# Layer 1's attention with three projection banks, per-head exponentials and the routing of its experts inside the tile loop

**Trace summary.** How to read it: one execution, slowest core, us unless ns; L and a number is a source line. 1 busy time by engine, 2 the same in 40 slices (tenths; PEclk the granted TensorE clock), 3 DMA queues, 4 the chain that set the end, 5 groups by cost and what they waited for, 6 DMA issues and landing times. The chain is left out here.

```text
span 2168.5 us, 32499 instructions
## 1 busy us (share of the span) xinstructions
PE 1760.0 (81%) x11092; PEld 1254.3 (58%) x11092; DVE 1315.1 (61%) x3022; ACT 653.7 (30%) x1452; POOL 670.7 (31%) x770
## 2 busy tenths in 40 slices
PE   3888874877999999998399477777659889999986
PEld 2445544654666565666365244444536689999975
DVE  1788874345666666666333589988623465565653
ACT  1334330333343334332033233333113322222211
POOL 2566546014343433332500345443420111100000
PEclk9888875898999999999599688888579999999986
DMA  9200014333000000000222400000422210000001
GB/s 367 91 4 6 4 40 155 110 102 95 18 12 15 18 18 12 6 7 20 93 89 82 151 19 18 14 19 2 143 85 88 71 31 24 25 22 13 11 3 39
DMA packets 101364, 116.34 MB, mean 54 GB/s; under 512 B 19402, under 2 KB 92500, under 8 KB 99156
## 3 DMA queue, kind: packets, MB, share of 16 engines
q1 hardware_dynamic: 88192, 70.99, 10.6%
q0 software_dynamic: 9216, 25.18, 3.6%
q10 hardware_dynamic: 3796, 18.09, 2.1%
HBM read 66.51 MB, written 47.71 MB: 53 GB/s over the span
## 5 line engine op out<-in xcount | busy, mean ns | idle before, releaser
L791 POOL DMA_INDIRECT drawn_rows<-expert_rows,slots_i x96 | 93.7, 976 | 383.6 <-DMA expert_rows<-qk_all 224.7
L1696 PE MATMUL bank_s<-qk_all,o_all 128*64 128x512 f32 x384 | 146.7, 900 | 70.9 <-DVE E L1948 51.2
L759 DVE SCALAR_TENSOR_TENSOR E<-E,bank_p 128x128 f32<-128x128 f32 (+2 forms) x117 | 40.9, 349 | 243.6 <-ACT E L727 243.6
L678 PE MATMUL bank_p<-ffn_w,E 128*128 x468 | 175.1, 498 | 4.9 <-DVE qn L764 3.5
L1636 POOL TENSOR_TENSOR qk_all<-o_all,head_mask 128x512 f32<-128x512 f32 (+1 forms) x64 | 112.9, 1784 | 132.9 <-ACT o_all L1800 98.1
L1202 POOL TENSOR_TENSOR rnorm<-ssq_e,minus_half 128x4 f32<-128x4 f32 x128 | 133.0, 1039 | 10.0
L1214 DVE TENSOR_REDUCE ssq<-stage 128x4 f32<-128x512 f32 x128 | 87.8, 686 | 64.9 <-ACT stage L1143 57.0
L1028 PE MATMUL bank_p<-attn_w,xcT 128*128 128x512 f32 x256 | 123.9, 607 | 0.6 <-ACT xcT L1136 0.6
L1345 PE MATMUL bank_p<-xcT,attn_w 128*128 128x128 f32 x1024 | 123.0, 279 | 1.2 <-ACT xcT L1421 1.2
L1345 PEld LDWEIGHTS bank_p<-xcT,attn_w 128*128 128x128 f32 x1024 | 119.5, 194 | 3.6 <-ACT xcT L1421 1.8
L213 POOL TENSOR_TENSOR var<-mv,ln_eps 128x1 f32<-128x1 f32 x64 | 17.5, 273 | 335.2 <-DVE mv L195 335.1
(11 more groups left out here) (328 smaller groups left out, 4001.6 us busy)
## 6 DMA issues: line engine op xcount, KB each, us to landing
expert_rows<-ffn_w ACTq DMA_DIRECT2D x1, 17280.0 KB, 46.7
PT<-expert_rows SPq DMA_DIRECT2D x117, 128.0 KB, 2.0
expert_rows<-qk_all SPq DMA_DIRECT2D x117, 128.0 KB, 1.7
c_tok<-in_ctx_dram SPq DMA_DIRECT2D x64, 64.0 KB, 1.9
attn_w<-in_L_xattn_Wq_dram SPq DMA_DIRECT2D x2, 2048.0 KB, 8.1
attn_w<-in_L_xattn_Wo_dram SPq DMA_DIRECT2D x2, 2048.0 KB, 15.2
ffn_w<-in_L_ffn_Wd_dram SPq DMA_DIRECT2D x3, 1024.0 KB, 11.9
ffn_w<-in_L_ffn_wi_dram SPq DMA_DIRECT2D x4, 512.0 KB, 27.5
```

Of the source, the lines that this page charges most:

```text
L678: mm = pe.matmul(bank_p[j % 2][:, 0:2 * hid], rowsT[:, j % 2, k, :], wgu[k][:, e, :], start=(k == 0), stop=(k == KC - 1))
L791: pool.indirect_dma_start(drawn_rows[:, i % DRAWN, n, :], None, scratch, bass.IndirectOffsetOnAxis(slots_i[:, i // GROUP, n, i % GROUP:i % ...
L1696: mm = pe.matmul(bank_s[g % 2][rows, :], qkT_n[:, f, rows], kb[:, f, b, h0:h0 + 8, :], start=True, stop=True)
```

**Old kernel.**

- time before, median of 3 runs: 2168.83 us (2168.03 to 2169.87)
- profiled execution, its own time: 2170.22 us
- profiled execution, span: 2168.5 us
- granted TensorE clock, mean: 0.884
- PE busy: 1760.0 us (81%)
- DVE, ACT, POOL busy: 1315.1, 653.7, 670.7 us
- layer 1's attention: first and last start of its projections: 490.9 and 991.6 us
- routing of layer 1, from the last sum of the attention to the first expert block: 1014.5 to 1078.5 us
- PE busy between 1014 and 1096 us, at a granted clock of 0.60: 43.52 of 82 us

**Task.**

```python
# layer 1, attention: 16 heads of 128; 32 pairs of 64 queries and 64 keys
q = rmsnorm((hidden_states @ Wq).reshape(B, Sq, H, D), gq)
k = rmsnorm((encoder_hidden_states @ Wk).reshape(B, Skv, H, D), gk)
scores = jnp.einsum('bqhd,bkhd->bhqk', q, k) * scale
attn = jax.nn.softmax(scores, axis=-1)
out = jnp.einsum('bhqk,bkhd->bqhd', attn, v).reshape(B, Sq, H * D) @ Wo
...
# layer 1, experts: the best 2 of 8 for each token
topk_w, topk_idx = jax.lax.top_k(softmax(x @ Wr), K)
out = sum over the two of topk_w * ((silu(x @ Wg) * (x @ Wu)) @ Wd)
...
x = x + jnp.tanh(g_xattn[1]) * _L1_xattn_ref(_layernorm(x), ctx_1024, ...)
x = x + jnp.tanh(g_ffn[1]) * _L1_ffn_ref(_layernorm(x), ...)
```

**Modification.** Layer 1's attention is written anew. Its projections go round a ring of three PSUM banks, and everything that is turned (x, heads, the routing's rows) goes through one bank, in a fixed order. The softmax's subtraction and sum on VectorE go: ScalarE takes the exponential of each head by itself (16 operations a tile in place of 2), with the negated maximum as bias, and sums as it goes. The squares stay as they are, four heads in one ScalarE operation, summed by VectorE. The values are multiplied with 64 rows of context on each half of the partitions, without the rows of zeros, and the two halves write to different banks; layer 3's attention gets the same. The routing of layer 1's experts is done tile by tile inside the attention loop, up to two tiles behind, with its scatters on GpSimd; the separate routing block runs for the other layers alone. There are two scratches in DRAM, used by turns, and both are cleared at the start. In all expert parts the stores are issued by GpSimd in place of SyncE, and in layer 1 the load of the next weights is issued by ScalarE.

In the diff below most removed lines are left out too.

```diff
...
+                for one in scratch:
+                    act.dma_start(one.rearrange("(p r) d -> p (r d)", p=P).rearrange("p (a b) -> p a b", b=ZEROS),
+                                  ffn_w[:, 8192:8192 + ZEROS].unsqueeze(1).broadcast_to([P, 10, ZEROS]))\
+                        .then_inc(scratch_cleared, 16)
...
+            def pool_deviation(pool, i):
+                pool.wait_ge(sem(aggr), at(aggr, i, 1))
+                pool.tensor_tensor(small(i, 9, 1), small(i, 7, 1), ln_eps[:, :], ALU.add).then_inc(sem(var), 1)
+                pool.wait_ge(sem(var), at(var, i, 1))
+                pool.tensor_tensor(small(i, 8, 1), small(i, 9, 1), minus_half[:, 0:1], ALU.pow).then_inc(sem(rstd), 1)
...
+            def pe_turn(pe, i, bank):
+                pe.wait_ge(sem(applied), at(applied, i, 1))
+                for k in range(KC):
+                    mm = pe.transpose(bank[:, k * P:(k + 1) * P], xn_r[:, i % XR, k * P:(k + 1) * P], ident[:, :])
+                return mm
...
+            def pe_logits(pe, i, bank):
+                if i == 0:
+                    pe.wait_ge(weights_in[key], nw)
+                for k in range(KC):
+                    mm = pe.matmul(bank[:, 0:EXPERTS], xT_r[:, i % 2, k, :], wr[:, k, :], start=(k == 0), stop=(k == KC - 1))
+                return mm.then_inc(sem(logits), 1)
...
+            def dve_choose(dve, i, bank, taken, count):
+                lg, top, top_i = small(i, 16, EXPERTS), small(i, 24, EXPERTS), small(i, 32, EXPERTS).bitcast(U32)
+                pick, chose = small(i, 48, 2, EXPERTS), small(i, 64, EXPERTS)
+                dve.wait_ge(sem(logits), at(logits, i, 1))
+                dve.tensor_copy(lg, bank[:, 0:EXPERTS]).then_inc(taken, 1)
+                dve.wait_ge(taken, count)
+                dve.max(top, lg).then_inc(sem(maxed), 1)
+                dve.wait_ge(sem(maxed), at(maxed, i, 1))
+                dve.max_index(top_i, top, lg).then_inc(sem(indexed), 1)
+                dve.tensor_tensor(leads_all[:, i:i + 1], top[:, 0:1], top[:, 1:2], ALU.subtract).then_inc(sem(leads_taken), 1)
+                dve.wait_ge(sem(indexed), at(indexed, i, 1))
+                dve.tensor_tensor(pick, iota8[:, :].unsqueeze(1).broadcast_to([P, 2, EXPERTS]),
+                                  top_i[:, 0:2].unsqueeze(2).broadcast_to([P, 2, EXPERTS]), ALU.is_equal)\
+                    .then_inc(sem(picked), 1)
+                dve.wait_ge(sem(picked), at(picked, i, 1))
+                dve.tensor_tensor(chose, pick[:, 0, :], pick[:, 1, :], ALU.add).then_inc(sem(chosen), 1)
+                dve.wait_ge(sem(chosen), at(chosen, i, 1))
+                dve.tensor_tensor(carried[:, i + 1, :], carried[:, i, :], chose, ALU.add).then_inc(sem(carried_on), 1)
...
+            def pe_rank(pe, i, bank):
+                pe.wait_ge(sem(chosen), at(chosen, i, 1))
+                pe.matmul(bank[:, 0:EXPERTS], earlier[:, :], small(i, 64, EXPERTS), start=True, stop=False)
+                return pe.matmul(bank[:, 0:EXPERTS], ones[:, :], carried[:, i, :], start=False, stop=True).then_inc(sem(ranked), 1)
...
+            def dve_place(dve, i, bank, taken, count):
+                prod, slot = small(i, 72, 2, EXPERTS), small(i, 88, 2)
+                dve.wait_ge(sem(ranked), at(ranked, i, 1))
+                dve.tensor_tensor(prod, small(i, 48, 2, EXPERTS), bank[:, 0:EXPERTS].unsqueeze(1)
+                                  .broadcast_to([P, 2, EXPERTS]), ALU.mult).then_inc(taken, 1)
+                dve.wait_ge(taken, count)
+                dve.tensor_reduce(slot, prod, AX, ALU.add).then_inc(sem(placed), 1)
+                dve.wait_ge(sem(placed), at(placed, i, 1))
+                dve.tensor_copy(slots_i[:, :, i], slot).then_inc(sem(slotted), 1)
...
+            def pool_scatter(pool, i, n):
+                pool.wait_ge(sem(slotted), at(slotted, i, 1))
+                pool.indirect_dma_start(scratch[layer % 2], bass.IndirectOffsetOnAxis(slots_i[:, n, i:i + 1].bitcast(U32), 0),
+                                        xn_r[:, i % XR, :], None).then_inc(scattered[i % XR], 16)
...
+                @block.gpsimd
+                def _(pool):
                     def store_rows(j):
+                        r = pool.value_load(block_row[0:1, j:j + 1], min_val=0, max_val=SCRATCH_BLOCKS - 1)
+                        pool.wait_ge(sem(kept), at(kept, j, 1))
+                        pool.dma_start(scratch_blocks[layer % 2][r], rows_out[:, j % RING, :]).then_inc(rows_stored[j % RING], 16)
                     for j in range(NB):
                         store_rows(j)
...
+                    if layer == 1:
+                        load_next(act, key)
...
+            turn_order, job_order = [("x", 0)], []
+            for i in range(TILES):
+                turn_order += [("qk", i, j) for j in range(6)] + ([("x", i + 1)] if i + 1 < TILES else [])
+                turn_order += [("route", i - 1)] * (i >= 1) + [("qk", i, 6), ("qk", i, 7)]
+                job_order += [("qk", i, 0), ("qk", i, 1)] + [("logits", i - 2)] * (i >= 2) + [("qk", i, j) for j in range(2, 5)]
+                job_order += [("rank", i - 2)] * (i >= 2) + [("qk", i, j) for j in range(5, jobs)]
+            turn_order += [("route", TILES - 1)]
+            job_order += [(n, i) for i in (TILES - 2, TILES - 1) for n in ("logits", "rank")]
+            turn_no, job_no = ({k: n for n, k in enumerate(order)} for order in (turn_order, job_order))
+            turn_done, turn_free = (S(n, len(turn_order), 1) for n in ("turns_done", "turns_copied"))
+            proj, job_free = S("projected", jobs), S("jobs_taken", len(job_order), 1)
+            turn_bank = bank_t[0]
+            ring = [bank_p[0], bank_p[1], bank_t[1]]
+            def job_bank(k):
+                return ring[job_no[k] % 3]
...
                     def turn(i, j):
+                        pe.wait_ge(sem(job_free), at(job_free, 0, job_no["qk", i, j] + 1))
+                        turn_free_for(("qk", i, j))
                         for h in range(4):
+                            mm = pe.transpose(turn_bank[:, h * P:(h + 1) * P], qn[:, j % 2, h * P:(h + 1) * P], ident[:, :])
+                        mm.then_inc(sem(turn_done), 1)
...
+                    def values(i, g):
+                        pe.wait_ge(sem(pT), at(pT, i, g + 1))
+                        if g == 0:
+                            pe.wait_ge(sem(s["ce"][i % 2]), at(s["ce"][i % 2], i // 2, 32))
+                        for b in range(2):
+                            for a in range(2):
+                                half = slice(a * SEQ, (a + 1) * SEQ)
+                                mm = pe.matmul(values_bank(g, a)[:, b * 256:(b + 1) * 256], c_rows[i % 2][half, b, :],
+                                               PT[half, g, :, b * SEQ:(b + 1) * SEQ], start=True, stop=True)
                         mm.then_inc(sem(pv), 1)
...
+                    turn_x(0)
+                    for i in range(TILES):
+                        back = i >= 1
                         project(i, 0)
                         project(i, 1)
+                        if back:
                             sum_heads(i - 1, 0)
+                        if i >= 2:
+                            route_logits(i - 2)
+                        project(i, 2)
                         turn(i, 0)
+                        if back:
+                            turn_probs(i - 1, 1)
+                        project(i, 3)
                         turn(i, 1)
+                        if back:
                             sum_heads(i - 1, 1)
+                            values(i - 1, 1)
+                        project(i, 4)
                         turn(i, 2)
                         turn(i, 3)
+                        if i >= 2:
+                            route_rank(i - 2)
                         project(i, 5)
+                        if back:
+                            sum_heads(i - 1, 2)
                         score(i, 0)
+                        project(i, 6)
                         turn(i, 4)
                         turn(i, 5)
+                        if back:
+                            sum_heads(i - 1, 3)
                         project(i, 7)
+                        if i + 1 < TILES:
+                            turn_x(i + 1)
+                        turn_probs(i, 0)
+                        if back:
+                            route_turn(i - 1)
                         turn(i, 6)
                         turn(i, 7)
+                        values(i, 0)
                         score(i, 1)
...
                     def exps(i, g):
+                        act.wait_ge(sem(smx), at(smx, i, g + 1))
+                        for h in range(8):
+                            ins = act.activation(E[:, g, h, :], bank_s[g][:, h * SEQ:(h + 1) * SEQ], ACT.Exp,
+                                                 bias=smax[:, g, 0, h:h + 1], accum_out=ssum[:, g, 0, h:h + 1])
+                        ins.then_inc(sem(ex), 1)
...
```

(111 more changed lines are left out.)

462 lines of the change are left out of this document (250 added, 212 removed).

**Forecast.** TensorE was taken to bound both attention loops, and a chain of GpSimd scatters the routing between them. Terms of -47 - 25 + 12 + 4 = -56 us gave about 2113 us; the prediction was 2112 us, range 2070 to 2155.

**Effect.** Change in run time: +5.4%.

The changed kernel takes 2286.97 us (median of 4 runs, 2285.05 to 2289.82) against 2169.07 us before (median of 4 runs): 1.0545 times the time before, 95% interval 1.0527 to 1.0563. It is 118 us slower, where a gain of 57 us was forecast. The granted clock falls from 0.884 to 0.861 over the span.

A forecast was written before the change was run, and what follows sets the result against it.

The forecast's parts named there:

- The routing's chain behind the attention shrinks by 47 us.: Between layer 1's last attention sum and first expert block, the 64 us shrink to a last-tile tail; about 47 us go.
- The values' halves run side by side.: In both attention loops, partition halves working together halve the values' time: 1.7 us a tile, 27 us over 16 tiles each.
- the 25 us counted for layer 3: Layer 3's attention loop, where TensorE has no idle time, was to gain 25 us from the values' halves.
- Layer 1's loop loses 12 us.: Layer 1's attention loop takes on 42 us of routing, against 27 us from values and some TensorE idle time: +12 us.
- The third bank takes waits away and the single bank gives some back.: In layer 1's loop, the third bank removes part of TensorE's 2 us idle a tile; the single turning bank returns some.
- The second clearing and the moved transfers cost 4 us.: Clearing a second scratch and moving transfers to other engines may cost 4 us.
- The strongest way to slower.: Single-bank waits add 64 us and halves don't overlap, losing 52 us of savings: 2229 us; chance of slower overall 0.09.

**Why the prediction was wrong.**

The main cause of the slowdown is the loop of layer 1's attention, which went from 30.7 to 40.0 us a tile (140 us in all), for the most part because the routing was put where TensorE waits for it. With the routing taken out of the loop and run as a block of its own again, a tile took 34.0 us; with the routing left in and only moved to later places in the written orders, 34.9 us, and the kernel took 2212.0 us in place of 2287.0. The second cause is the second clearing at the start, 43.5 us: issued in the middle of the first attention instead (tile 5 of 16, counted from 0), it cost nothing that shows, and the kernel took 2248.1 us.

- *The routing's chain behind the attention shrinks by 47 us.* Right: 64.0 us became 19.0, 45 less.
- *The values' halves run side by side.* The mechanism was right: the halves start within 0.01 us of each other, a pair every 0.21 us, so that a matmul of both halves (two passes) takes 0.43 us where each half took that before. The Trainium skill, in "TensorEngine Tiling (Array Packing)", Restrictions and Gotchas, has row tiles write to different PSUM banks; the change does so, and the trace agrees. The size was wrong. Of the 25 us counted for layer 3, 6.6 came in its attention loop and 3.4 in the whole layer: TensorE's busy time in the loop fell by 16.5 us only, and TensorE, which had had next to no idle time there, now waited 9.8 us for VectorE's copies of the values. The same page, under Performance Considerations, warns that tiling speeds up TensorE but not the copies out of PSUM; the trace agrees, with that wait. In layer 1 no run takes the halves apart.
- *Layer 1's loop loses 12 us.* This term failed: it lost 140. I priced the routing by TensorE's work, 2.6 us a tile. With the routing TensorE's busy time did grow by 2.2 us a tile, but 3.8 us of idle time came with it. Even of the 2.2 a part is the lower clock: with the routing in later places the same matmuls added 0.9 us, and no idle time. TensorE takes its work in a written order, so each step of the routing that is not ready holds up everything behind it: the turned rows waited for VectorE (20.3 us in 15 tiles), the logits took a slot of the ring and the next projection then waited for a scaling (30.7 us), and the routing's layer norm stood ahead of the next tile's (18.3 us, 9.0 without the routing).
- *The third bank takes waits away and the single bank gives some back.* About even with the routing out: one bank for turned data and a ring of three for projections took 34.0 us a tile, and so did two and two. With the routing in the loop the first was better by 30 us, one swap on VectorE included.
- *The per-head exponentials were not priced at all.* One head took ScalarE 0.33 us and a read of the accumulator 0.22 us more, 2.3 us for eight heads where one operation took 0.63. With the routing out and two banks for turned data, going back to the single exponential made a tile 2.0 us shorter, 34.0 to 32.0. With the routing in the loop it was worth 0.6 us in one run: the waits for the routing's rows and for a bank to project into fell by 28 us in 15 tiles, but the wait for the probabilities grew by 11.5 and TensorE's busy time by 6.9.
- *The second clearing and the moved transfers cost 4 us.* This term failed too: the clearing cost 43.5. I had not priced the queue that it slows. SyncE had four loads of weights to issue ahead of the third context tile; sharing with two clearings they took it 63.6 us in place of 31.3, the tile's load was issued only after them, and the tile was turned 41 us later than before. The Trainium skill, in "DMA: Bandwidth & Descriptors", Queues, rings and completion order, says that each transfer engine goes round its queues packet by packet; the trace agrees in so far as the weights on one queue slowed when the clearing on another doubled.
- *The strongest way to slower.* It named the single turning bank and halves that don't overlap. Neither was the main cause. The copies out of the single bank did hold TensorE, for 2.9 us a tile where 4 were feared, but with a second bank, taken from the ring, the kernel was 30 us slower, and with the routing out of the loop the second bank made no difference; and the halves do overlap.

The sums close: the stretches of the two traces add up to the 118 us. Of the 139.6 us that the loop lost, 76.7 went when the routing moved to later places, 13.3 more when it left the loop, 31.0 more with the single exponentials (and two banks for turned data), and 18.6 stay (the last three figures rest on one run each). The lower clock is part of the price: 0.90 in the loop against 1.00 before; in the tile looked at, the granted clock was 0.50 for 5 us and more after a run of waits (1.75 of 5.80 us busy). For the same matmuls TensorE's busy time in the loop was 469.4 us at 0.90 and 450.2 at 0.93, with the routing in later places. No run joins the later routing and the later clearing; by subtraction, 2212 less 43, they would stand at some 2169 us, the time before (an estimate).

What stays open: the last 1.2 us a tile between the loop with the routing out, two turning banks and whole exponentials (32.0) and the loop before (30.7); and the 16 us that layer 0's experts gained, which no run takes apart. The stores had moved to GpSimd and the loads no longer alternated with them on one queue; that this is the reason is argued, not shown, and the experts of layers 1 and 2 did not gain (116.2 us became 117.8, and 122.9 became 123.0).

**What to carry to other kernels.**

When work is moved into a loop in which one engine runs a fixed order, its price depends on whether each step is ready when its turn comes; the engine's own time for it was the smaller part here (2.2 of 6.0 us a tile). Try such steps a stage later than they could go, and where their results take no slot that the next step needs; here that brought a tile from 40.0 to 34.9 us. A transfer that looks free should be checked against the queues it slows and what stands behind them in order.

**What was not expected of the hardware.**

An exponential with a sum shows as two instructions on ScalarE: 330 ns for 128x64 values and 224 ns for the read of the accumulator (medians of 256). They overlap in part: eight heads took 2.3 us, where one exponential of all 128x512 values without a sum took 0.63.

A granted clock of 0.50 after a stretch in which TensorE was busy for a third of the time was seen in the tile looked at: short waits were paid for again in the matmuls behind them, where pairs of the values started 0.43 us apart in place of 0.21.
